# Gate and up adapters as three products of 256 columns, with a new order of the sign and factor pieces

### Which function is being tuned?

```python
def _L1_cond_ref(x, W_gate, W_up, W_down, A_gate, B_gate, A_up, B_up, A_down, B_down, lora_indices, layer_idx):
    B, N, H, F = (4, 128, 1024, 2752)
    L, R, RANK = (1, 16, 16)
    SCALE = 0.5
    def lora_add(base, inp, A, B):
        Ab = A[layer_idx][lora_indices]
        Bb = B[layer_idx][lora_indices]
        t = jnp.einsum('bri,bni->bnr', Ab, inp)
        return base + jnp.einsum('bor,bnr->bno', Bb, t) * SCALE
    gate = lora_add(jnp.einsum('bnh,fh->bnf', x, W_gate), x, A_gate, B_gate)
    up = lora_add(jnp.einsum('bnh,fh->bnf', x, W_up), x, A_up, B_up)
    act = jax.nn.silu(gate) * up
    return lora_add(jnp.einsum('bnf,hf->bnh', act, W_down), act, A_down, B_down)
...
x = x + _L0_ffn_ref(_L0_cond_ref(x, L0_cond_weights, itok_B_0_15), ...)
x = x + _L1_ffn_ref(_L1_cond_ref(x, ..., itok_B_2_6, 0), L1_ffn_weight, L1_ffn_bias)
```

### What does the change do?

`lora_b` still has three stationary operands for each tile, now one for each of three overlapping spans of columns (`SPANS`), and each holds four blocks of 32 rows. `lora_t` holds the matching blocks of 256 columns. A factor piece is written by six copies in place of four and by four subtractions in place of two. In a part, the sign piece and the first factor piece are turned ahead of the third gated product.

```diff
+SPANS = (slice(0, 256), slice(128, 384), slice(256, 512))
+HI_BLOCKS = ((0, 0, 0, 64), (2, 64, 64, 64), (0, 64, 0, 32), (1, 0, 32, 32), (1, 96, 64, 32), (2, 0, 96, 32))
+LO_BLOCKS = ((0, 96, 0, 0), (1, 32, 32, 0), (1, 64, 64, 2), (2, 32, 96, 2))
...
-        lora_t = sb("lora_t", [P, 2, 2, G], F32R)
+        lora_t = sb("lora_t", [P, 2, len(SPANS), 256], F32R)
...
+        def rank_columns(row, n, column, times):
+            columns = lora_t[row:row + 32, n].rearrange("p s t -> p (s t)")[:, column:column + P * times]
+            return columns.rearrange("p (i t) -> p i t", i=times)
...
-            def doubled(g, q, c, dsts, src):
+            def spread(g, q, c, spans, src):
                 act.wait_ge(piece_turned, piece_number(g, q, c) + 1)
-                for dst, (rows, _) in zip(dsts, HALVES):
-                    for to, _ in HALVES:
-                        last = copy(dst[to], src[rows])
+                for span, to, row, rows in HI_BLOCKS:
+                    last = copy(spans[span][to:to + rows], src[row:row + rows])
                 last.then_inc(piece_hi, 1)
...
                 for n in range(2):
-                    for j in range(4):
-                        tokens = slice(P * j, P * j + P)
-                        last = copy(lora_t[32 * j:32 * j + 32, n, :, tokens],
-                                    act_f[32 * n:32 * n + 32, tokens].unsqueeze(1).to_broadcast([32, 2, P]))
+                    for row, column, times, j in ((0, 0, 1, 0), (32, 128, 2, 1), (64, 384, 2, 2), (96, 640, 1, 3),
+                                                  (96, 0, 1, 0), (32, 640, 1, 3)):
+                        src = act_f[32 * n:32 * n + 32, P * j:P * j + P]
+                        last = copy(rank_columns(row, n, column, times),
+                                    src.unsqueeze(1).to_broadcast([32, times, P]))
...
                 unit(g, q, "nextG0", SPLIT_GU + 6)
                 gate_tile(g, q, 2)
+                sign_unit(g, q, "Sq", q)
+                lora_b_tiles(g, q, "nextB", q + 1, (0,))
                 act_tile(g, q, 2)
-                sign_unit(g, q, "Sq", q)
-                lora_b_tiles(g, q, "nextB", q + 1)
+                lora_b_tiles(g, q, "nextB", q + 1, (1, 2))
...
-            def doubled_low(g, q, c, kinds, src):
+            def spread_low(g, q, c, spans, src):
                 dve.wait_ge(piece_hi, piece_number(g, q, c) + 1)
-                for kind, (rows, _) in enumerate(HALVES):
-                    last = lo(kinds[2][rows], src[rows], kinds[kind][rows])
+                for span, to, row, hi in LO_BLOCKS:
+                    rows = slice(row, row + 32)
+                    last = lo(spans[span][to:to + 32], src[rows], spans[hi][rows])
                 last.then_inc(piece_lo, 1)
...
                 unit_lows(g, q, first_of("nextG0", g), SPLIT_GU + 6)
+                sign_part(g, q, "Sq", q)
+                dve.wait_ge(nat_b_full, 256 * (NQ * g + q + 2))
+                lora_b_turn(g, q, "nextB", 0)
                 act_tile(g, q, 2)
-                sign_part(g, q, "Sq", q)
+                lora_b_turn(g, q, "nextB", 1)
                 act_low(g, q, 2)
-                lora_b_tiles(g, q, "nextB", q + 1)
+                lora_b_low(g, q, "nextB", 0)
+                lora_b_turn(g, q, "nextB", 2)
+                for j in range(1, PT):
+                    lora_b_low(g, q, "nextB", j)
                 for i in range(3):
                     add(g, q, i)
...
-            def adapter_product(dst, kinds, n, last):
-                for kind, (_, tokens) in enumerate(HALVES):
-                    pe.matmul(dst[:, tokens], kinds[kind], lora_t[:, n, 1, tokens], start=False, stop=False)
-                return pe.matmul(dst, kinds[2], lora_t[:, n, 0, :], start=False, stop=last)
+            def adapter_product(dst, spans, n, last):
+                for i, tokens in enumerate(SPANS):
+                    mm = pe.matmul(dst[:, tokens], spans[i], lora_t[:, n, i, :], start=False,
+                                   stop=last and i == len(SPANS) - 1)
+                return mm
```

More of the change, by code:

```diff
@@ L620, in build_layers, with rest_columns @@
         HALVES = ((slice(0, P // 2), slice(0, G // 2)), (slice(P // 2, P), slice(G // 2, G)))
-        def rest_columns(kind):
-            return lora_b_rem[:, kind].rearrange("p t (n f) -> p (t n) f", n=2)[:, 0::3, :]
+        def rank_columns(row, n, column, times):
+            columns = lora_t[row:row + 32, n].rearrange("p s t -> p (s t)")[:, column:column + P * times]
+            return columns.rearrange("p (i t) -> p i t", i=times)
+        def rest_columns(span):
+            return lora_b_rem[:, span].rearrange("p t (n f) -> p (t n) f", n=2)[:, 0::3, :]
         def rank_bank_pair(j):
@@ L710, in lora_b_tiles @@
                     c = b_piece(g, name, j)
-                    doubled(g, q, c, [lora_b[:, kind, j].rearrange("p t f -> p (t f)") for kind in range(2)],
-                            bank_of(c)[:, 0:256])
+                    spread(g, q, c, [lora_b[:, span, j].rearrange("p t f -> p (t f)") for span in range(3)],
+                           bank_of(c)[:, 0:256])
             def mixing(g, e):
@@ L931, in first_layer_all @@
                 c = first_of("BREM", g)
-                doubled(g, 0, c, [rest_columns(kind) for kind in range(2)],
-                        bank_of(c)[:, 0:P].rearrange("p (t f) -> p t f", t=2))
+                spread(g, 0, c, [rest_columns(span) for span in range(3)],
+                       bank_of(c)[:, 0:P].rearrange("p (t f) -> p t f", t=2))
             def group(g, last):
@@ L1132, in lora_b_low @@
                 c = b_piece(g, name, j)
-                doubled_low(g, q, c, [lora_b[:, kind, j].rearrange("p t f -> p (t f)") for kind in range(3)],
-                            bank_of(c)[:, 0:256])
+                spread_low(g, q, c, [lora_b[:, span, j].rearrange("p t f -> p (t f)") for span in range(3)],
+                           bank_of(c)[:, 0:256])
             def lora_b_tiles(g, q, name, part):
@@ L1151, in lora_b_rest_low @@
                 c = first_of("BREM", g)
-                doubled_low(g, 0, c, [rest_columns(kind) for kind in range(3)],
-                            bank_of(c)[:, 0:P].rearrange("p (t f) -> p t f", t=2))
+                spread_low(g, 0, c, [rest_columns(span) for span in range(3)],
+                           bank_of(c)[:, 0:P].rearrange("p (t f) -> p t f", t=2))
             def mixing(g, e):
@@ L1203, in ranks @@
                     rows = slice(32 * n, 32 * n + 32)
-                    for j in range(4):
-                        to, tokens = 32 * ((j + 2) % 4), slice(P * j, P * j + P)
-                        last = lo(lora_t[to:to + 32, n, 1, tokens], act_f[rows, tokens], rank_hi_words[rows, tokens])
+                    for j, (to, column) in enumerate(((64, 0), (0, 256), (96, 384), (0, 640))):
+                        tokens = slice(P * j, P * j + P)
+                        last = lo(rank_columns(to, n, column, 1)[:, 0], act_f[rows, tokens], rank_hi_words[rows, tokens])
                 last.then_inc(rank_lo, 2)
@@ L1722, in gate_up_rest_adapter @@
                 for t in range(2):
-                    mm = adapter_product(ps[:, 2, :], [lora_b_rem[:, kind, t, :] for kind in range(3)], t, t == 1)
+                    mm = adapter_product(ps[:, 2, :], [lora_b_rem[:, span, t, :] for span in range(3)], t, t == 1)
                 mm.then_inc(rest_psum, 1)
@@ L1745, in gate_up_adapter @@
                     pe.wait_ge(piece_lo, START + low_number(g, q - 1, first_of("nextB", g) + 3))
-                adapter_product(ps[:, k % 3, :], [lora_b[:, kind, j, t, :] for kind in range(3)], t, True)\
+                adapter_product(ps[:, k % 3, :], [lora_b[:, span, j, t, :] for span in range(3)], t, True)\
                     .then_inc(up_psum if t else gate_psum, 1)
```

### What does the profiler show before the change?

How to read it: one execution, slowest core, us unless ns; L and a number is a source line. 1 busy time by engine, 2 the same in 40 slices (tenths; PEclk the granted TensorE clock), 3 DMA queues, 4 the chain that set the end, 5 groups by cost and what they waited for, 6 DMA issues and landing times.

```text
span 1912.0 us, 31027 instructions
## 1 busy us (share of the span) xinstructions
PE 1894.1 (99%) x8912; PEld 1587.8 (83%) x8912; DVE 1473.4 (77%) x2471; ACT 754.2 (39%) x1417; POOL 541.9 (28%) x935
## 2 busy tenths in 40 slices
PE   7999999999999999999999999999999999999999
PEld 6888888888888888888888888888888888888887
DVE  6987777777778777777777877777887778777786
ACT  4453433344344444333434333434334433334431
POOL 3652122214324221221523322222061322222100
PEclk9999999999999999999999999999999999999999
DMA  9875544544576555443657555555355655556412
GB/s 235 182 144 108 107 100 99 109 95 127 151 140 128 122 101 115 99 99 71 157 138 140 122 120 111 111 107 105 69 157 138 121 121 123 111 111 122 96 41 44
DMA packets 329652, 224.65 MB, mean 117 GB/s; under 512 B 182120, under 2 KB 320232, under 8 KB 329568
## 3 DMA queue, kind: packets, MB, share of 16 engines
q1 hardware_dynamic: 289920, 194.72, 46.8%
q0 software_dynamic: 36352, 24.19, 6.9%
q10 hardware_dynamic: 3296, 4.72, 0.7%
HBM read 210.64 MB, written 12.58 MB: 117 GB/s over the span
## 4 chain that ended last, share of the span: by engine, by line
PE 97%; DVE 1%; DMA 1%; issue 1%; SPq 0%; POOLq 0%; ACT 0%; DVEq 0%; POOL 0%
PE ps L1623 28%; PE ps L1625 28%; PE ps L1624 28%; PE ps L1843 4%; PE ps L1689 2%; PE ps L1690 2%; PE ps L1770 2%; PE ps L1643 1%; PE ps L1708 1%; DMA nat_down<-x 0%; PE ps L1653 0%; DMA nat_c<-L_cond_weights 0%; PE ps L1887 0%; PE ps L1874 0%; DVE hidden L990 0%
## 5 line engine op out<-in xcount | busy, mean ns | idle before, releaser
L1623 PE MATMUL ps<-x,split 128*128 128x512 f32 x1376 | 537.5, 391 | 0.3 <-DVE split L990 0.3
L1625 PE MATMUL ps<-x,split 128*128 128x512 f32 x1376 | 536.3, 390 | 0.0
L1624 PE MATMUL ps<-x,split 128*128 128x512 f32 x1376 | 535.4, 389 | 0.0
L678 ACT ACTIVATE split<-ps 128x512 fp32r<-128x512 f32 x344 | 203.1, 599 | 432.3 <-DVE ps L1004 429.3
L570 POOL DMA_DIRECT2D nat_ad<-L_cond_A_down x224 | 136.9, 618 | 747.8 <-DVE ps L1004 738.5
L1625 PEld LDWEIGHTS ps<-x,split 128*128 128x128 f32 x1376 | 258.3, 188 | 55.8
L1624 PEld LDWEIGHTS ps<-x,split 128*128 128x128 f32 x1376 | 258.4, 188 | 54.9
L1623 PEld LDWEIGHTS ps<-x,split 128*128 128x128 f32 x1376 | 259.0, 188 | 48.1 <-DVE split L990 0.5
L1623 PE MATMUL ps<-hidden 128*128 128x512 f32 x672 | 261.5, 389 | 0.0
L1624 PE MATMUL ps<-hidden 128*128 128x512 f32 x672 | 261.5, 389 | 0.0
L1625 PE MATMUL ps<-hidden 128*128 128x512 f32 x672 | 261.4, 389 | 0.0
(11 more groups left out here) (145 smaller groups left out, 2652.9 us busy)
## 6 DMA issues: line engine op xcount, KB each, us to landing
nat<-L_cond_W_gate SPq DMA_DIRECT2D x336, 128.0 KB
nat<-L_cond_W_up SPq DMA_DIRECT2D x336, 128.0 KB
nat_down<-L_cond_W_down SPq DMA_DIRECT2D x112, 384.0 KB, 6.4
nat_a<-L_ffn_weight SPq DMA_DIRECT2D x128, 128.0 KB, 4.6
nat<-effective_weight SPq DMA_DIRECT2D x24, 512.0 KB
nat<-x SPq DMA_DIRECT2D x16, 512.0 KB
nat_b<-L_cond_B_gate POOLq DMA_DIRECT2D x224, 24.0 KB, 2.3
nat_b<-L_cond_B_up POOLq DMA_DIRECT2D x224, 24.0 KB, 2.4
```

The lines of the kernel that those rows point to most:

```text
L678: act.activation(dst, src, func).then_inc(piece_hi, 1)
L1623: pe.matmul(dst, a[0], b[0], start=first, stop=False)
L1624: pe.matmul(dst, a[0], b[1], start=False, stop=False)
L1625: return pe.matmul(dst, a[1], b[0], start=False, stop=last)
```

### What were the times without the change?

| what | value |
|---|---|
| time, median of 3 runs | 1914.21 us (1912.9 to 1915.78) |
| time of the profiled execution | 1913.66 us |
| span of the profiled execution | 1912.0 us |
| TensorE (PE) products busy | 1894.1 us, 99% of the span |
| VectorE (DVE) busy | 1473.4 us, 77% |
| ScalarE (ACT) busy | 754.2 us, 39% |
| chain that ended last | PE 97%, DVE 1%, DMA 1%, issue 1% |
| granted TensorE clock | 1.0 |

### What was expected?

TensorE was taken to bound the kernel, busy 1894.1 of 1912.0 us. 1914.2 less 19 for shorter adapter products plus 2 for the first group's head gave 1897 us, range 1892 to 1905.

### What happened to the run time?

Change in run time: -0.51%.

| | before | after |
|---|---|---|
| median time, six runs each | 1914.86 us (1912.9 to 1915.78) | 1904.81 us (1903.97 to 1906.16) |
| ratio, 95% interval | | 0.9949 [0.9937, 0.9962] |
| profiled execution, time and span | 1913.66 and 1912.0 us | 1905.55 and 1903.9 us |
| busy: PE, DVE, ACT | 1894.1, 1473.4, 754.2 us | 1879.8, 1550.9, 818.4 us |
| chain that ended last | PE 97%, DVE 1% | PE 87%, DVE 6%, ACT 3%, issue 3% |

The kernel became 10 us faster, a little over half of the 17 that were forecast. The chain of waits tells where to look: before, it ran along TensorE almost alone; now VectorE and ScalarE have stretches of it.

What follows compares the result with a forecast made beforehand.

Steps and rivals of the forecast that it cites:

- the 17 that were forecast: Whole kernel: 19 us off TensorE's adapter products, 2 us back for the first group's head; chance of faster 0.88.
- 256 of 1,024 columns less: Adapter products on TensorE: each falls from 0.47 to 0.36 us, 0.11 less; 176 products give 19 us.
- a copy or subtraction on fewer partitions costs the same: Factor pieces on ScalarE and VectorE: still 0.39 us a copy, 0.43 a subtraction; a part gains 2.4 and 2.6 us.
- would hide the extra work in the parts: Parts: about 1.8 us of sign and first factor turns go into VectorE's 2.60 us wait before the third gate product.
- about 0.36 had been worked out: VectorE in a part: last subtraction at about 658.3, before the add's start at 658.66.
- strongest way to a slower kernel: Pieces alternate between engines, 5.0 us more a part; 0.9 us stall in 24 parts, 22 us, 1917 us; slower: 0.07.
- The waits of VectorE (2.60 and 1.67 us): VectorE in a part: waits 2.60 us before its third gate product and 1.67 before the first add.
- the forecast reckoned 0.6: Add's bank in a part: about 0.6 us of slack, TensorE needing that bank only two tiles later.
- the allowance of 2 us, once: First group's head, factor pieces right ahead of the remainder's adapter: 2 us lost, once.
- the large term: Adapter products on TensorE: 19 us saved over 176 products.

### Why the prediction missed half of the gain

The main cause of the outcome: 176 adapter products, 44 in each of four groups, give TensorE, which bounds the kernel, 4.98 us a group, 19.9 us in all; and TensorE lost 9.6 us of it to new stops, 7.2 of them behind the longer writing of the factor pieces, most in the head of the first group. With all pieces written by four copies and two subtractions, as before, and the new products and order kept (the blocks then do not match the products, so that kernel serves for its time alone), no add stopped TensorE, its stops fell from 11.9 to 4.7 us (2.3 before the change), and the kernel took 1898.57 us; the change as it is takes 1904.81, against 1914.86 before.

- That 256 of 1,024 columns less would give 0.11 us a product, 19 us in all, held: an adapter product went from 0.47 to 0.35 us, with three loads of stationary operands as before, and its products of 256 columns stood 0.118 us apart on average. The Trainium skill (TensorE: Matmul & The Clock Gate, section Back-to-back issue gap) lists 262 cycles at 2.4 GHz as the isolated gap of one matmul of 256 columns, an estimate of 0.109 us; the measurement is 8% above the page.
- That a copy or subtraction on fewer partitions costs the same held: the copies had 379 ns before and have 376 on average now, the subtractions 422 and 421. The Trainium skill (VectorE: DVE Perf Modes, section The TRN2 errata) puts a fixed cost on each instruction and the rest on the elements in a partition; the halved rows at equal price agree.
- That the new order, with the sign piece and the first factor piece turned ahead of the third gated product, would hide the extra work in the parts held for the second part of a group and later: VectorE still waited 0.32 us for the down product ahead of its first add out of that product's PSUM bank, where about 0.36 had been worked out. Without the new order the same products stop TensorE in each of 24 parts, 1.0 to 1.2 us in most of them, and the kernel took 1932.95 us. The forecast's strongest way to a slower kernel, the two engines taking turns on the pieces so that 0.9 us stop TensorE in each part even with the new order, did not come about: in a later part the time from the gated product's start to the end of the last subtraction grew by 1.3 us, not by 5.0 less 1.8.
- It failed for the first part of each group. The waits of VectorE (2.60 and 1.67 us) had been read from the second part of the second group and were used for all 24. In the first part of that group VectorE waited only 1.74 us for the third gated product, where the order puts about 1.8 us of turns, and in the first group's only 0.28. The wait shrinks besides, since TensorE itself comes sooner: from the end of VectorE's work ahead of it to the start of that product's last adapter product it was 1.30 us before and 0.74 after. So the sign and factor turns pushed the gated product back, and the last subtraction ended about 1 us after the add could have started: from the start of the down tile's last product to the add it was 0.50 us before and 1.46 after. The bank of that add gave some 0.3 us of slack (an estimate: the add came 0.96 us late, and TensorE stood 0.62), where the forecast reckoned 0.6. TensorE stopped there for 2.9 us in four groups.
- The step that failed most is the allowance of 2 us, once, for the head of the first group, where factor pieces stand right ahead of the remainder's adapter. There 4.8 us were lost. The allowance left out that ScalarE does the factor pieces, the copies into the stacked ranks `lora_t` (eight became twelve, a price the forecast did not set down) and the remainder's piece in one row: 7.6 us became 10.4. It left out that the next weights stand behind the same row, so that TensorE stopped twice, for 1.6 us each time; and that the granted clock then fell to 0.50 for 3 us, another 1.6. With the factor pieces of this head alone written as before, the kernel took 1901.91 us, the first stop and the half clock went, and the second shrank to 0.7.
- Nothing was allowed for TensorE overtaking VectorE elsewhere. Behind the first group's first part it stopped for 1.0 us. Neither the order nor the factor pieces explain most of that: with the old order it was 1.1, with all factor pieces written as before still 0.8. VectorE has next to no wait in that part, 0.28 us ahead of its third gated product in the kernel before, and there TensorE comes sooner while the copies into `lora_t` are longer; how much is due to either is not shown.

The time thus ended at the slow end of the range of 1892 to 1905 us: the direction and the large term were right, the loss was 9.6 us and not 2. Two things stay open. The causes of the 2.4 us of stops that remain with the old writes are argued and not shown. And with the old writes 17.5 us were to be had by those stops, but 15.9 were measured: about 1.0 us of the difference stands in weight products behind the adapters that follow one another more slowly, for a reason that is not shown, and the rest is within the spread of the runs.

### What carries over to other kernels?

When the bounding engine is made faster by giving its feeders more to do, read the slack of the feeders in each stage of the kernel, its head and the first pass of a loop above all, and not in one steady pass. There the feeders are already late, and extra work shows up as stops. The faster engine also comes sooner, which takes slack from them by itself (1.30 us became 0.74 here). An order that moves feeder work into a wait can be worth nothing alone (1914.89 us) and decide everything together with the other half of a change (1904.81 against 1932.95).

### What did the runs show of the hardware?

- After two stops of TensorE of 1.6 us each, with nine products between them, the granted clock went from 1.00 to 0.50 for 3 us; it did so in the change and again, at the same two stops, with the order of the pieces put back. With one stop of 0.7 us at the same place, in two other kernels, it stayed at 1.00. The products of 512 columns stood 0.43 us apart in that stretch and 0.23 elsewhere. The Trainium skill (TensorE: Matmul & The Clock Gate, section What's actually happening) has two levels, 1.2 and 2.4 GHz; these distances agree.
- A load of a stationary operand is listed with 188 ns, and yet three products of 256 columns with a new operand each follow one another every 0.12 us. The listed length of a load did not bound their pace.
